# Stack copies begun by kind, and a half tile's quantising that waits for the rounding ahead of it at one later step

## The chip, the cores and the metric
One core of a Trainium2 chip runs the whole program once. The number is the device time of that run in microseconds (us). The kernel before was timed three times: 4260.01, 4261.76 and 4263.86, median 4261.76. A profile is one more execution, recorded by the hardware profiler.

## What is computed
The input x is 8 sequences of 1024 rows of 256 numbers. Four residual blocks follow each other, each on layernorm(x):

```python
x = x + attn_a(layernorm(x))   # 16 equal heads share one 16-wide query = key (no private part), causal
x = x + ffn(layernorm(x))
x = x + attn_b(layernorm(x))   # latents, 16 heads, content 16 + rope 32 wide, causal
x = x + ffn(layernorm(x))

def fp4_quant_dequant(x):      # blocks of 16 along the last dim
    scale = maximum(max(abs(xb)) / 6, 1e-12)
    xn = xb / scale
    return GRID[searchsorted(MID, abs(xn))] * sign(xn) * scale
def ffn(x):                    # 256 -> 704 -> 256; every operand goes through fp4_quant_dequant
    h = silu(q(x) @ q(w_gate).T) * (q(x) @ q(w_up).T)
    return q(h) @ q(w_down).T
```

In attn_b a query head is its content part (16 rows) and its rope part (32 rows), and so is a key head. The kernel keeps the rope and content parts as pairs of f16, a high part and a low part (what the high part lost), and multiplies high by high, high by low and low by high.

## The kernel before, in words
**Phases.** The program is a row of phases. At the end of one, PE, ACT, DVE and POOL drain and report (`phase_end`), and SP, which issues nearly all DMAs, waits for the four reports, clears all semaphores and lets the next phase begin (`close`, lines 544 to 549). Phase 0 loads, phase 1 prepares the weights and runs attn_a of the first sequence, phase 2 its feed-forward alone, phase 3 its latents and the projection of head group 0. Then attn_b runs in groups of four heads, four phases (groups 0 to 3) for each of the 8 sequences, 32 in all. They start at 293.92, 384.48, 494.06, 604.30, 725.70 us and so on. In them attention of one group is the main task, and beside it goes other work, in a static order of planned times:
- group 0: output product of the sequence before, projection of group 1, and the whole second feed-forward of the sequence before (8 tiles)
- group 1: projection of group 2, attn_a of the next sequence
- group 2: projection of group 3, the first 3 tiles of the next sequence's first feed-forward
- group 3: the other 5 tiles, latents, and last the projection of group 0 for the next sequence

For the last sequence (phases 12 to 15) there is no next one, so the last group-3 phase projects nothing. A closing phase runs the last output product and a feed-forward alone. There are therefore eight phases that end with a projection: phase 3 and seven of group 3.

**The stack.** A projection (`project`) makes, first for the query side and then for the key side, a rope part of 128 rows (4 heads x 32) and a content part of 64 rows (4 heads x 16), each in two column halves. For a column half, DVE multiplies by cosine and sine (lines 1674, 1676), POOL adds (712), ACT copies the high rope part (1364, `hi_ready`), and POOL takes the low part (716, `rlo_ready`). For content, ACT copies the high part (1369, `hi_ready` too) and DVE takes the low part (1683, `lo_ready`). Both sides have their own buffers. Attention needs the parts in another layout: a stack of 128 rows for each head, made by copies through device memory in `stack` on SP's queue (lines 570 to 588). For a side it stores the four parts into rope_parts_d and content_parts_d and loads them back rearranged: three rope loads (rows 0 to 31, 32 to 63, 64 to 95) and two content loads (rows 96 to 111, 112 to 127). Before, SP first waits for the low rope part, the last to be ready, and for all four stores together ahead of the first load:

```python
sp.wait_ge(rlo_ready, 2 * (side + 1))      # then two rope stores
sp.wait_ge(lo_ready, 2 * (side + 1))       # then two content stores
sp.wait_ge(spilled, 16 * 4 * (side + 1))   # then three rope loads, two content loads
```

At the end SP waits for all ten loads (`stacked`, line 588). The next group's score steps (line 833), a feed-forward's first tanh behind a projection (1315) and attn_a's first exponential (1289) wait for `stacked` too. In a phase that ends with a projection, `close` comes right behind it.

**The quantising.** `quantise` (lines 1415 to 1441) is seven operations on DVE, in a chain: block maximum of |src| (1421), times a sixth with a floor (1425), reciprocal (1429), the product t1 = src x reciprocal (1432), its exponent bits (1435), the rounding constant t2 (1438), and t1 + t2 (1441). POOL then subtracts t2, which leaves the rounded value (739 for x, 756 for h, `x_rounded` and `h_rounded`), and multiplies it by the scale's two parts (743, 762). The scale itself POOL makes from the block maxima (721 to 724). x is quantised in pairs of tiles (4 a feed-forward), h in half tiles (16). t1 and t2 are one buffer each for x and one each for h, so a new half tile must not overwrite them before POOL has subtracted the one ahead. Before, DVE waits for that ahead of the block maximum (1603, 1625). DVE runs in order, so attention's row maxima (1497) and all else behind such a wait wait as well.

Of the kernel before, what the change touches and what calls it, by code (L numbers as in the profile page):

```python
# [59 lines left out]
class Chain:  # L60
# [10 lines left out]
    def wait(self):  # L71
        self.eng.wait_ge(self.sem, self.n)
# [98 lines left out]
def build(nc, x, wsh, bsh, wv, bv, wo, bo, wkv, gkv, wkd, wvd, wq, wqd, wkr, wqr, wob, wg, wu, wd,  # L171
          cosT, sinT, delta8, sel4, y):
    ctx = ExitStack()
    with ctx:
# [134 lines left out]
        def psem(name):  # L309
            phase_sems.append(sem(name))  # L310
            return phase_sems[-1]
# [48 lines left out]
        x_rounded = psem("x_rounded")  # L360
# [31 lines left out]
        hi_ready = psem("hi_ready")  # L392
        lo_ready = psem("lo_ready")
        rlo_ready = psem("rlo_ready")
        spilled = psem("spilled")
        stacked = psem("stacked")
        extras_in = psem("extras_in")

# [143 lines left out]
        @block.sync  # L542
        def _(sp):
            def close(p):
                sp.wait_ge(arrived, 4)
                sp.sem_clear(range(FIRST_SEM, LAST_SEM + 1))
                sp.sem_clear(arrived)
                sp.sem_clear(released[(p + 1) % 2])
                sp.drain().then_inc(released[p % 2], 1)

            def load(dst, src):
                sp.dma_start(dst, src).then_inc(loaded, 16)

            def load_x(b):
                sp.dma_start(XU[:, :, :], x[bass.ds(b, 1), :, :].rearrange("a (t p) c -> p (a t) c", p=P))\
                  .then_inc(loaded, 16)

            def store_y(b):
                sp.dma_start(y[bass.ds(b, 1), :, :].rearrange("a (t p) c -> p (a t) c", p=P), XV[:, :, :])\
                  .then_inc(stored, 16)  # L560
                sp.wait_ge(stored, 16)

            def extras():

                sp.dma_start(QX[32:96, :], CLQ[:, :]).then_inc(extras_in, 16)
                for s in range(G):
                    sp.dma_start(KX[32 + 16 * s:48 + 16 * s, s, :],
                                 CHK[16 * s:16 * s + 16, :]).then_inc(extras_in, 16)

            def stack(g):  # L570

                for side, dst in ((0, QS[g % 2]), (1, KS[g % 2])):
                    sp.wait_ge(rlo_ready, 2 * (side + 1))
                    for j, part in enumerate((RHI, RLO)):
                        sp.dma_start(rope_parts_d[side, j, :, :], part[side]).then_inc(spilled, 16)
                    sp.wait_ge(lo_ready, 2 * (side + 1))
                    for j, part in enumerate((CHI, CLO)):
                        sp.dma_start(content_parts_d[side, j, :, :], part[side][0:64, :]).then_inc(spilled, 16)  # L580
                    sp.wait_ge(spilled, 16 * 4 * (side + 1))
                    for j, part in enumerate((0, 0, 1) if side == 0 else (0, 1, 0)):
                        sp.dma_start(dst[32 * j:32 * j + 32, :, :], rope_parts_d[side, part, :, :]
                                     .rearrange("(s p) t -> p s t", p=32)).then_inc(stacked, 16)
                    for j, part in enumerate((0, 0) if side == 0 else (0, 1)):
                        sp.dma_start(dst[96 + 16 * j:112 + 16 * j, :, :], content_parts_d[side, part, :, :]
                                     .rearrange("(s p) t -> p s t", p=16)).then_inc(stacked, 16)
                sp.wait_ge(stacked, 16 * STACK_DMAS)

            def group_phase(p, n, old, new, b):  # L590
                extras()
                if n == 1:
                    if old:
                        if XV_PARTS[1]:
                            sp.wait_ge(d_added, len(XV_PARTS[1]))
                        store_y(b - 1)
                    sp.dma_start(XV[:, :, :], XU[:, :, :]).then_inc(moved, 16)
                    sp.wait_ge(moved, 16)
                    if new:
                        load_x(b + 1)  # L600
                if n < 3 or new:
                    stack((n + 1) % 4)
                sp.wait_ge(extras_in, 16 * 5)
                close(p)

            raw = RAWG.rearrange("p (c n) -> p c n", n=C)
            load(raw[:, 0:5, :], wg[0:640, :].rearrange("(c p) n -> p c n", p=P))
            load(raw[0:64, 5, :], wg[640:704, :])
            load(raw[64:128, 5, :], wu[0:64, :])
            load(raw[:, 6:11, :], wu[64:704, :].rearrange("(c p) n -> p c n", p=P))  # L610
            load_x(0)
            load(RAWD.rearrange("p (c n) -> p c n", n=HID), wd.rearrange("(c p) n -> p c n", p=P))
            sp.wait_ge(loaded, 16 * FIRST_LOADS)
            close(0)
            for dst, src in ((WOB[:, :, :], wob),
                             (RAW_WKV.rearrange("p (k n) -> p k n", k=KC), wkv),
                             (RAW_WQ.rearrange("p (k n) -> p k n", k=KC), wq),
                             (RAW_WKR.rearrange("p (k n) -> p k n", k=KC), wkr)):
                load(dst, src.rearrange(KPN, p=P))
            load(RAW_WQR, wqr)  # L620
            load(SEL[:, :], sel4)
            load(RAW_WKD[0:RKV, :], wkd)
            load(RAW_WVD[0:RKV, :], wvd)
            load(RAW_WQD, wqd)
            load(COS[:, :], cosT)
            load(SIN[:, :], sinT)
            load(GKV[0:RKV, :], gkv.rearrange("(p a) -> p a", a=1))
            sp.wait_ge(loaded, 16 * LATER_LOADS)
            close(1)
            close(2)  # L630
            stack(0)
            close(3)
            for n in range(4):
                group_phase(4 + n, n, False, True, 0)
            with sp.Fori(0, (NB - 2) // 2) as turn:
                for n in range(8):
                    group_phase(8 + n, n % 4, True, True, 2 * turn + (1 + n // 4))
            for n in range(4):
                group_phase(12 + n, n, True, False, NB - 1)
            close(16)  # L640
            store_y(NB - 1)
# [738 lines left out]
        def _(dve):  # L1380
# [31 lines left out]
                ve.scalar_tensor_tensor(S8[:, 3, :], MV[:, :, 0], -1.0, S8[:, 1, :], ALU.mult,  # L1412
                                        ALU.mult).then_inc(moments_ready, 1)

            def quantise(src, t1, t2, bm, nb, floor, max_ready, number, done, t0, dt):

                go, wait = chain[0].go, chain[0].wait
                yield t0  # L1420
                ve.tensor_reduce(bm[:, 0, :], blocks(src), AX.X, ALU.max,
                                 apply_absolute_value=True).then_inc(max_ready, 1)
                yield t0 + 0.16 * dt
                dve.wait_ge(max_ready, number)
                go(ve.scalar_tensor_tensor(bm[:, 2, :], bm[:, 0, :], SIXTH_DOWN,
                                           FLOOR[:, floor:floor + 1].broadcast_to([P, nb]), ALU.mult, ALU.max))
                yield t0 + 0.24 * dt
                wait()
                go(ve.reciprocal(bm[:, 2, :], bm[:, 2, :]))
                yield t0 + 0.34 * dt  # L1430
                wait()
                go(ve.tensor_tensor(blocks(t1), blocks(src), spread(bm[:, 2, :], nb), ALU.mult))
                yield t0 + 0.54 * dt
                wait()
                go(ve.tensor_scalar(t2.bitcast(I32), t1.bitcast(I32), EXPONENT, None, ALU.bitwise_and))
                yield t0 + 0.68 * dt
                wait()
                go(ve.tensor_scalar(t2, t2, 1.0, MAGIC, ALU.max, ALU.mult))
                yield t0 + 0.8 * dt
                wait()  # L1440
                ve.tensor_tensor(t1, t1, t2, ALU.add).then_inc(done, 1)  # L1441
# [148 lines left out]
            def ff_chains(xb, tiles, first, alone, t0, k, before):  # L1590
                for t, kind, i in ff_times(tiles, first, alone)[0]:
# [4 lines left out]
                    elif kind == "pair":  # L1596
# [2 lines left out]
                        dve.wait_ge(xn_ready, 2 * i + 2)  # L1599
                        if i == 0 and not alone:  # L1600
                            dve.wait_ge(rlo_ready, 4)
                        if i >= 1:
                            dve.wait_ge(x_rounded, i)
                        if i >= 2:
                            dve.wait_ge(xq_parts, 2 * i - 2)
                        yield from quantise(XNF[:, cols], Q1, Q2, BMX[:, i % 2, :, :], 32, 1, xmax_ready, i + 1, xq_ready,
                                            t0 + k * t, 0.9 * k)
                    elif kind == "h":

                        yield t0 + k * t  # L1610
# [10 lines left out]
                        dve.wait_ge(h_ready, i + 1)  # L1621
                        if i >= 2:
                            dve.wait_ge(hq_parts, 2 * i - 2)
                        if i >= 1:
                            dve.wait_ge(h_rounded, i)
                        yield from quantise(HB, H1, H2, BMH[:, i % 2, :, :], HH // BLK, 1, hmax_ready, i + 1, hq_ready,
                                            t0 + k * (t + 0.26), 0.7 * k)

            def latents(t0, k, before):
                if before:  # L1630
# [98 lines left out]
```

## Time and profile before

| | |
|---|---|
| profiled execution | 4264.92 us, span 4263.2 us |
| busy share of the span | PE 77%, DVE 65%, POOL 41%, ACT 36% |
| chain that ended last | PE 38%, DVE 25%, POOL 13%, issue 11%, ACT 5%, DMA 5% |
| its one DMA line | BIG<-content_parts_d 3% |
| mean granted PE clock | 0.887 of full speed |

PE, DVE, ACT and POOL are the four engines with work, SPq is SP's queue of DMAs. BIG holds the stacks. SC holds the rope and content parts and the buffers of the feed-forward. The chain is followed back from the last instruction: at each step to what released it, or to the instruction before it on its engine. Times within the execution are in us from its start. A phase of groups 0 to 3 starts with SP's issue of QX<-CLQ (line 565), by which the phases are told apart.

### The profile page before, as it was taken

Reading aid. Unit: us, or ns where it says so; the run is one execution under the profiler, and the core shown is the slowest. Engines: PE = TensorE matmul, PEld = TensorE weight load, DVE = VectorE, ACT = ScalarE, POOL = GpSimd, SP = SyncE. Lnnn points to the kernel's source line nnn. Section 1 sums busy time; section 2 is a strip of 40 time slices with the busy share of each in tenths; the row PEclk is TensorE's granted clock in tenths of the full one; section 3 lists DMA queues with packets and bytes.
Section 4 is the critical chain, followed back from the end, with each engine's and each line's share of the span. In section 5 each row is a group of like instructions: output and inputs, shape, how many; then the busy total and the mean of one; then the engine's idle time right before and its main releaser. Section 6 shows DMA issues by size and latency. Waiting matters only on the chain.

```text
span 4263.2 us, 59090 instructions
## 1 busy us (share of the span) xinstructions
PE 3285.9 (77%) x21180; PEld 1745.6 (41%) x21180; DVE 2764.7 (65%) x6518; ACT 1544.9 (36%) x3108; POOL 1729.6 (41%) x2542
## 2 busy tenths in 40 slices
PE   5558877788878887688787887788877778778876
PEld 3323444444434444354343444344443444434324
DVE  6844574956759566585767757486584956759447
ACT  2224333343333433334343333334333343323432
POOL 2621252633526244362444515354252633426216
PEclk8779988998989998799988998889998999879988
DMA  1022101121020210302102111112101121030300
GB/s 62 1 61 68 36 5 38 35 67 38 4 72 1 67 38 3 73 1 67 38 16 59 54 29 26 38 35 67 38 4 49 24 67 38 4 72 1 83 15 11
DMA packets 96894, 160.48 MB, mean 38 GB/s; under 512 B 13904, under 2 KB 33232, under 8 KB 95568
## 3 DMA queue, kind: packets, MB, share of 16 engines
q1 hardware_dynamic: 94704, 155.76, 14.5%
q8 instruction: 172, 2.82, 0.3%
q14 instruction: 130, 1.06, 0.1%
q10 hardware_dynamic: 1888, 0.84, 0.1%
HBM read 81.05 MB, written 58.72 MB: 33 GB/s over the span
## 4 chain that ended last, share of the span: by engine, by line
PE 38%; DVE 25%; POOL 13%; issue 11%; ACT 5%; DMA 5%; SPq 1%; POOLq 0%; ACTq 0%; DVEq 0%; another core or an unknown queue 0%
DVE NM L1497 8%; PE PS L1009 4%; POOL HQ L762 4%; PE PS L1152 4%; PE PS L820 4%; PE PS L855 3%; DMA BIG<-content_parts_d 3%; PE PS L1082 3%; PE PS L856 3%; PE PS L950 2%; POOL SC L756 2%; PE PS L1149 2%; PE PS L838 2%; PE PS L884 2%; PE PS L933 1%
## 5 line engine op out<-in xcount | busy, mean ns | idle before, releaser
L1228 ACT ACTIVATE BIG<-PS 128x512 f32<-128x512 f32 (+3 forms) x1536 | 699.3, 490 | 1027.9 <-PE PS L856 1025.8
L1497 DVE TENSOR_REDUCE NM<-PS 128x1 f32<-128x512 f32 (+3 forms) x1536 | 800.3, 547 | 154.6 <-PE PS L841 107.0
L838 PE MATMUL PS<-BIG 128*128 128x512 f16 (+3 forms) x1536 | 489.6, 352 | 283.9 <-DVE NM L1497 195.2
L855 PE MATMUL PS<-BIG 128*128 128x512 f16 (+3 forms) x1536 | 512.3, 341 | 82.9 <-DVE NM L1497 37.5
L1009 PE MATMUL PS<-WGU_hi,SC 128*128 128x352 f16 x2048 | 500.4, 337 | 66.0 <-DVE SC L1614 45.6
L856 PE MATMUL PS<-QX,KX 128*128 128x512 f16 (+3 forms) x1536 | 509.0, 339 | 0.0
L686 POOL TENSOR_SCALAR_AFFINE_SELECT BIG<-BIG 128x512 f32<-128x512 f32 x256 | 172.5, 675 | 797.1 <-ACT BIG L1228 796.9
L712 POOL TENSOR_TENSOR SC<-SC 128x512 f32<-128x512 f32 x128 | 161.9, 1265 | 732.5 <-DVE SC L1676 732.5
L756 POOL TENSOR_TENSOR SC<-SC 128x352 f16<-128x352 f32 x256 | 238.7, 932 | 364.5 <-DVE SC L1441 354.8
L820 PE MATMUL PS<-BIG,VB 128*32 128x512 f32 (+3 forms) x3072 | 350.8, 531 | 24.9 <-POOL BIG L686 24.9
L838 PEld LDWEIGHTS PS<-BIG 128*128 128x128 f16 x1536 | 150.5, 100 | 533.5 <-DVE NM L1497 379.9
L1322 ACT ACTIVATE SC<-PS 128x768 f16<-128x768 f16 x256 | 207.5, 811 | 338.3 <-PE PS L1064 338.2
L1009 PEld LDWEIGHTS PS<-WGU_hi,SC 128*128 128x128 f16 x2048 | 198.7, 104 | 251.7 <-issue 95.1
L855 PEld LDWEIGHTS PS<-BIG 128*128 128x128 f16 x1536 | 152.7, 100 | 337.3 <-ACT BIG L1228 103.0
L1082 PE MATMUL PS<-WD_hi,SC 128*128 128x256 f16 x1536 | 257.0, 287 | 35.1 <-ACT SC L1322 34.6
L1009 PE MATMUL PS<-WGU_lo,SC 128*128 128x352 f16 x1024 | 259.1, 338 | 0.0
L841 PE MATMUL PS<-TRI,IDB 128*128 128x128 bf16 x1024 | 232.7, 230 | 0.0
L1316 ACT ACTIVATE SC<-PS 128x352 f32<-128x352 f32 x256 | 118.7, 463 | 304.9 <-PE PS L1009 304.1
L1674 DVE TENSOR_TENSOR SC<-PS,COS 128x512 f32<-128x512 f32 x128 | 88.3, 690 | 208.8 <-PE PS L1152 112.0
L762 POOL TENSOR_TENSOR HQ<-SC,BMH 128x352 f16<-128x352 f16 x256 | 209.1, 817 | 0.0
L762 POOL TENSOR_TENSOR HQ<-SC,BMHT 128x352 f16<-128x352 f16 x256 | 200.2, 782 | 20.1
L1082 PEld LDWEIGHTS PS<-WD_hi,SC 128*128 128x128 f16 x1536 | 149.1, 103 | 100.0 <-ACT SC L1322 66.0
(215 smaller groups left out, 6084.4 us busy)
## 6 DMA issues: line engine op xcount, KB each, us to landing
BIG<-rope_parts_d SPq DMA_DIRECT2D x192, 256.0 KB, 3.9
rope_parts_d<-SC SPq DMA_DIRECT2D x128, 256.0 KB, 2.4
BIG<-content_parts_d SPq DMA_DIRECT2D x128, 128.0 KB, 5.6
XU<-n_L_attn_a_hidden_states SPq DMA_DIRECT2D x8, 1024.0 KB, 6.4
content_parts_d<-SC SPq DMA_DIRECT2D x64, 128.0 KB, 2.6
XV<-XU SPq DMA_DIRECT2D x8, 1024.0 KB, 4.7
out_y<-XV SPq DMA_DIRECT2D x8, 1024.0 KB, 4.7
content_parts_d<-CLQ SPq DMA_DIRECT2D x32, 128.0 KB, 2.6
```

Source lines behind the costliest of these rows:

```text
L756: po.tensor_tensor(HV, H1, H2, ALU.subtract).then_inc(h_rounded, 1)
L762: po.tensor_tensor(blocks(HQ[:, i % 2, j, 0:HH]), blocks(HV), spread(scale, HH // BLK), ALU.mult).then_inc(hq_parts, 1)
L820: last = mm(PS[32 * s:32 * s + 32, 3 + c, q0 - 512 * c:512], VB[:, g % 2, kt, s, :], PT[:, n % 2, s, 0:q1 - q0], start=(kt == 0), stop=(kt ...
L838: last = mm(o[:, 0:w], q[:, s, qt * P:(qt + 1) * P], kk[:, s, k0:k1], start=True, stop=not diagonal)
L841: last = mm(o[:, w - P:w], IDB[:, :], TRI[:, :], start=False, stop=True)
L855: mm(o[:, 0:q1 - q0], kk[:, s, kt * P:(kt + 1) * P], q[:, s, q0:q1], start=True, stop=False)
L856: mm(o[:, 0:q1 - q0], KX[:, s, kt * P:(kt + 1) * P], QX[:, q0:q1], start=False, stop=True).then_inc(e_psum, 1)
L1009: last = mm(o[:, 0:HH], XQP[:, xh, at:at + P], WGU[wh][:, k, n0:n0 + HH], start=(n_mm == 0), stop=(n_mm == 5))
L1082: last = mm(o[:, 0:C], HQT[:, half, hh * 384 + j * P:hh * 384 + (j + 1) * P], WD[wh][:, 3 * half + j, :], start=(n_mm == 0), stop=(n_mm == ...
L1228: ac.activation(PT[:, n % 2, s, 0:q1 - q0], ring(u, kind)[:, 0:q1 - q0], ACT.Exp, scale=SCALE_B).then_inc(e_done, 1)
L1322: ac.activation(HQT[:, i % 2, :], ht_bank(i, alone).bitcast(F16)[:, 0:768], ACT.Copy).then_inc(hqt_ready, 1)
L1497: ve.tensor_reduce(out, o[:, 0:k1 - k0], AX.X, ALU.max, negate=True).then_inc(m_done, 1)
```

## The change
`stack` stores and loads by kind. Content stores wait for `lo_ready` alone, the high rope store for `hi_ready`, the low rope store for `rlo_ready`. Each kind counts its landings on its own semaphore, and its loads wait for that alone: first the content loads, then the two loads of the high rope part, last the one of the low rope part. Number, shapes and targets of the copies stay.

In `quantise` the wait for the rounding ahead moves from before the block maximum to before the product that overwrites t1.

```diff
-        spilled = psem("spilled")
+        content_spilled = psem("content_spilled")
+        high_spilled = psem("high_spilled")
+        low_spilled = psem("low_spilled")
...
                 for side, dst in ((0, QS[g % 2]), (1, KS[g % 2])):
-                    sp.wait_ge(rlo_ready, 2 * (side + 1))
-                    for j, part in enumerate((RHI, RLO)):
-                        sp.dma_start(rope_parts_d[side, j, :, :], part[side]).then_inc(spilled, 16)
+                    def rows(j, part):
+                        sp.dma_start(dst[32 * j:32 * j + 32, :, :], rope_parts_d[side, part, :, :]
+                                     .rearrange("(s p) t -> p s t", p=32)).then_inc(stacked, 16)
+
                     sp.wait_ge(lo_ready, 2 * (side + 1))
                     for j, part in enumerate((CHI, CLO)):
-                        sp.dma_start(content_parts_d[side, j, :, :], part[side][0:64, :]).then_inc(spilled, 16)
-                    sp.wait_ge(spilled, 16 * 4 * (side + 1))
-                    for j, part in enumerate((0, 0, 1) if side == 0 else (0, 1, 0)):
-                        sp.dma_start(dst[32 * j:32 * j + 32, :, :], rope_parts_d[side, part, :, :]
-                                     .rearrange("(s p) t -> p s t", p=32)).then_inc(stacked, 16)
+                        sp.dma_start(content_parts_d[side, j, :, :], part[side][0:64, :]).then_inc(content_spilled, 16)
+                    sp.wait_ge(hi_ready, 4 * (side + 1))
+                    sp.dma_start(rope_parts_d[side, 0, :, :], RHI[side]).then_inc(high_spilled, 16)
+                    sp.wait_ge(rlo_ready, 2 * (side + 1))
+                    sp.dma_start(rope_parts_d[side, 1, :, :], RLO[side]).then_inc(low_spilled, 16)
+                    sp.wait_ge(content_spilled, 16 * 2 * (side + 1))
                     for j, part in enumerate((0, 0) if side == 0 else (0, 1)):
                         sp.dma_start(dst[96 + 16 * j:112 + 16 * j, :, :], content_parts_d[side, part, :, :]
                                      .rearrange("(s p) t -> p s t", p=16)).then_inc(stacked, 16)
+                    sp.wait_ge(high_spilled, 16 * (side + 1))
+                    for j in (0, 1) if side == 0 else (0, 2):
+                        rows(j, 0)
+                    sp.wait_ge(low_spilled, 16 * (side + 1))
+                    rows(2 if side == 0 else 1, 1)
                 sp.wait_ge(stacked, 16 * STACK_DMAS)
...
-            def quantise(src, t1, t2, bm, nb, floor, max_ready, number, done, t0, dt):
+            def quantise(src, t1, t2, bm, nb, floor, max_ready, number, done, t0, dt, rounded=None):
...
                 wait()
+                if rounded is not None:
+                    dve.wait_ge(*rounded)
                 go(ve.tensor_tensor(blocks(t1), blocks(src), spread(bm[:, 2, :], nb), ALU.mult))
...
-                        if i >= 1:
-                            dve.wait_ge(x_rounded, i)
...
-                                            t0 + k * t, 0.9 * k)
+                                            t0 + k * t, 0.9 * k, (x_rounded, i) if i >= 1 else None)
...
-                        if i >= 1:
-                            dve.wait_ge(h_rounded, i)
...
-                                            t0 + k * (t + 0.26), 0.7 * k)
+                                            t0 + k * (t + 0.26), 0.7 * k, (h_rounded, i) if i >= 1 else None)
```

## Rows read from the trace of the kernel before

**Rows 1.** SP's own waits: line, releaser: us in total, times, longest.
```profile
SPq L546 <- DMA BIG<-content_parts_d: 45.4, 32, 5.8
```
**Rows 2.** SP's queue in time: start, us, line, copy, count; three phase ends.
```profile
280.59 0.82 SPq L577 DMA_DIRECT2D rope_parts_d<-SC  x2
...
285.75 1.27 SPq L583 DMA_DIRECT2D BIG<-rope_parts_d  x3
...
293.92 0.48 SPq L565 DMA_DIRECT2D QX<-CLQ  x1
...
708.73 1.28 SPq L583 DMA_DIRECT2D BIG<-rope_parts_d  x3
...
713.86 0.81 SPq L577 DMA_DIRECT2D rope_parts_d<-SC  x2
...
718.05 1.27 SPq L583 DMA_DIRECT2D BIG<-rope_parts_d  x3
...
725.70 0.50 SPq L565 DMA_DIRECT2D QX<-CLQ  x1
...
3768.79 0.81 SPq L577 DMA_DIRECT2D rope_parts_d<-SC  x2
...
3772.75 1.28 SPq L583 DMA_DIRECT2D BIG<-rope_parts_d  x3
...
3781.76 0.49 SPq L565 DMA_DIRECT2D QX<-CLQ  x1
```
**Rows 3.** Engines in time at the first group-3 end: start, us.
```profile
702.74 0.68 DVE L1683 SCALAR_TENSOR_TENSOR CLQ<-PS,SC 64x512 f16<-64x512 f32 x1 [1.53 <-ACT SC L1369]
...
711.00 0.68 DVE L1683 SCALAR_TENSOR_TENSOR SC<-PS,CHK 64x512 f16<-64x512 f32 x1 [0.42 <-ACT CHK L1369]
...
712.67 1.16 POOL L716 TENSOR_TENSOR SC<-SC 128x512 f16<-128x512 f32 x1 [0.74 <-ACT SC L1364]
...
720.09 0.42 DVE L1517 TENSOR_TENSOR AO<-PS,RD 128x256 f32<-128x256 f32 x1
```
**Rows 4.** In time: a phase that the engines end.
```profile
383.49 0.42 DVE L1517 TENSOR_TENSOR AO<-PS,RD 128x256 f32<-128x256 f32 x1
...
384.48 0.49 SPq L565 DMA_DIRECT2D QX<-CLQ  x1
```
**Rows 5.** Windows: us, busy of five engines, then PEclk, DMA share, GB/s.
```profile
719.00:719.50 0.50, 0.50 (x6) 0.39 (x4) 0.29 (x2) 0.00 (x0) 0.00 (x0) 1.00 0.94 180
719.50:720.00 0.50, 0.12 (x2) 0.00 (x0) 0.50 (x2) 0.00 (x0) 0.00 (x0) 1.00 0.94 348
...
720.50:721.00 0.50, 0.00 (x0) 0.00 (x0) 0.01 (x1) 0.00 (x0) 0.00 (x0) 0.60 1.10 197
...
723.00:723.50 0.50, 0.00 (x0) 0.00 (x0) 0.00 (x0) 0.00 (x0) 0.00 (x0) 0.50 0.97 107
723.50:724.00 0.50, 0.00 (x0) 0.00 (x0) 0.00 (x0) 0.00 (x0) 0.00 (x0) 0.50 0.48 82
```
**Rows 6.** DMA issues of the page: KB each, median us to landing.
```profile
BIG<-rope_parts_d SPq DMA_DIRECT2D x192, 256.0 KB, 3.9
...
content_parts_d<-SC SPq DMA_DIRECT2D x64, 128.0 KB, 2.6
```
**Rows 7.** Groups by shape: busy us, mean ns | idle before, releasers.
```profile
L1316 ACT ACTIVATE SC<-PS 128x352 f32<-128x352 f32 x256 | 118.7, 463 | 304.9 <-PE PS L1009 304.1 <-DMA BIG<-content_parts_d 0.2
...
L1421 DVE TENSOR_REDUCE BMH<-SC 128x22 f32<-128x352 f32 x256 | 132.3, 517 | 6.0
```
**Rows 8.** Line 1421: ns min/median/max; what DVE waited for (us, times).
```profile
L1421 DVE TENSOR_REDUCE BMX<-XN x64: 674/680/687, 119.7 to 4194.9; 128x32 f32<-128x512 f32 x64
...
  POOL SC L739: 19.1, 16
```
**Rows 9.** DVE in time: a group-0 phase, a group-2 phase.
```profile
774.62 0.69 DVE L1421 TENSOR_REDUCE BMX<-XN 128x32 f32<-128x512 f32 x1 [0.85 <-POOL SC L739]
...
1047.84 0.52 DVE L1614 SCALAR_TENSOR_TENSOR SC<-SC,PS 128x352 f32<-128x352 f32 x1 [2.53 <-ACT SC L1316]
```

## The prediction
> **What bounds the kernel now.** I began with the page's chain of waits: no engine holds it alone (PE 38%, DVE 25%, POOL 13%), but one DMA line stands in it, the load of the stacks from content_parts_d, with 3%. SP's own waits say where: SP waited 45.4 us for that load ahead of the phase barrier (line 546), 32 times, at most 5.8 us [rows 1]. The reader should see that 45.4 us is not spread over 32 phases. Eight ends carry it: the phase of the first projection and the seven group-3 phases that still project (8 x 5.4 = 43 us); in the others the stack is in place long before.
>
> One end, read in order of time on SP's queue and the engines [rows 2, 3]: the last content half is written by DVE at 711.68 (711.00 + 0.68), the last high rope half by ACT just ahead of POOL's start at 712.67, the last low rope half by POOL at 713.83. Only then does SP store anything of the key side, at 713.86. Its first load is issued at 718.05, 4.19 us later, and the next phase starts at 725.70, 11.84 us later. The engines were done at 720.51 [rows 3]. Where the engines end a phase, the next one starts 0.57 us after DVE's last write (383.91 to 384.48) [rows 4]; here it would be 721.08. So this end has 4.62 us that only the DMAs cost.
>
> Over the seven group-3 ends (first and last shown in [rows 2]) the way from the first store to the next phase is 11.84, 11.62, 12.36, 12.58, 12.80, 11.92 and 12.97 us, mean 12.30; from the first store to the first load mean 4.07; so from the first load to the next phase 8.23. In the first projection phase these are 13.33, 5.16 and 8.17.
>
> The half-microsecond windows of the first end tell what the 8.23 us are: the loads' bytes flow from 719.0 to 724.0, in ten windows whose rates sum to 1.05 MB, which is the whole stack of a side (three rope loads of 256 KB and two content loads of 128 KB), with the DMA engines full (share 0.94 to 1.21) until 723.5 (five of the ten shown in [rows 5], the first and the last among them). The burst is limited by rate, not by latency: about 1 us from issue to first bytes, 4.8 us of flow, 1.4 us to the landing, 0.4 us for the barrier.
>
> **Part 1, the copies by kind.** Nothing is removed: still four stores and five loads a side, some 0.43 us of SP's time each. Three waits a side become six, each a few hundredths on a queue that idles. What moves is when the stores and loads of the last side start.
>
> Content stores wait for lo_ready: issued at 711.70 and about 712.2. A content store lands 2.6 us after its issue [rows 6], so at 714.8. High store: at 712.7, landed before that load turn comes. Low store: at 713.86 as before. SP's turns are then: content loads from 714.8 (0.9 us), high loads from 715.75 (0.9 us), and the low load at about 716.7, when its store has landed (713.86 + 2.6 = 716.5). First load: 0.95 us after the old first store, where it was 4.19 (4.07 in the mean). SP is free by then. The query side moves ahead likewise: its content is written at 703.42 [rows 3], so its first load moves from 708.73 [rows 2] to about 706.5, its last turn ends at about 708.8, and its burst, 4.8 us of flow from 707.5 on, is over near 712.3, ahead of the key side's stores.
>
> I let the burst last what it lasted, 8.23 us from first load to next phase, since its bytes are the same. Next start: 0.95 + 8.23 = 9.18 us, against 12.30: 3.12 us less. Seven ends: 21.8 us. The first projection phase has nothing beside its stores, and the query side's burst delayed them more: its content is written 2.5 us ahead, the first load comes at about +0.75, the next phase at 0.75 + 8.17 = 8.9 against 13.33: 4.3 us, 1 for 1. Sum 26.1 us.
>
> Bounds for one end. From above: the engines, 6.65 + 0.57 = 7.22 us after the old first store, so 12.30 - 7.22 = 5.08 us. From below: loads that flow one after another, three of 256 KB at 197 GB/s and two of 128 KB at 107 GB/s [rows 5], 4.0 + 2.45 = 6.4 us for 4.8; and the low store, now in their midst, another 0.75 us at 348 GB/s: 3.12 - 1.6 - 0.75 = 0.8 us. I take 3.12 as nearest to rows of this very burst, and keep 0.8 and 5.1 for the range.
>
> The rows show 197 GB/s while loads to 32 partitions flow and 107 or less in the tail, where content loads to 16 partitions flow [rows 5]. The Trainium skill (SBUF — State Buffer, Door 1: The DMA port swizzle) says that the rate of a transfer follows from the SBUF ports that its partitions reach, 189 GB/s for partitions 0 to 31 and 104 for 0 to 15; the trace agrees. By that rule alone, no two loads side by side, an estimate for the burst is 4.2 + 2.5 = 6.7 us and the gain of an end 1.2 us. The rule speaks against the change, as the slow content loads now stand first.
>
> In the other phases the loads come earlier too and nobody waits: the score matmuls' waits list no DMA, and tanh waited 0.2 us for the stack in all its 256 turns [rows 7]. I count 0.
>
> **Part 2, the moved wait.** It lets DVE's block maximum, the floor and the reciprocal run ahead of POOL's rounding of the tile before. For the 256 half tiles of h, DVE idled 6.0 us in all ahead of the maximum, 0.02 us each, a bare issue gap [rows 7]: 0. For x, the rounding cost 19.1 us, 16 times [rows 8], always at pair 1: 1.5 us in each of nine feed-forwards and about 0.85 us in the seven of group-0 phases. In a feed-forward of a group-2 phase DVE waits again, 2.53 us for tanh, right behind pair 1 [rows 9]; the maxima done earlier only lengthen that. The two stand-alone ones have the same wait. So nine of sixteen give 0. In group 0, DVE has work without a gap behind the wait (0.85 us at 774.62 [rows 9]): at most 7 x 0.85 = 6 us, at least 0, as DVE has idle patches further on; I take half, 3 us. What DVE does in the freed time lies beside POOL's subtraction; the maximum takes 674 to 687 ns in all 64 turns, beside POOL or not [rows 8]. Behind the multiply that now waits are attention's maxima, but three operations and an attention maximum come first, over 2 us, and the rounding ends after 0.85.
>
> **Sum.** 26.1 + 3 = 29.1 us. The profiled execution took 4264.9 us (span 4263.2 and 1.7 around it): 4235.8. It lies 3.2 us over the median of the runs, 4261.8, so 4232.6; I say 4233.
>
> **Rivals.**
> *Loads side by side: more.* If neighbours in the new order overlap better (348 GB/s was reached for half a microsecond) the engines set the ends: 7 x 5.08 = 35.6, and in the first phase, with its last load issued at +2.9 and landing after 3.9 [rows 6], 6.8 + 0.4 against 13.33: 6.1. With 3 from part 2: 44.7 us, 4217. For it: two neighbouring loads of the key side go to partitions 0 to 31 and 64 to 95, no longer to 0 to 31 and 32 to 63. Against it: five loads are still one MB on full DMA engines. PE's clock belongs here: it fell to 0.60 at 720.5 and was 0.50 then [rows 5]; a shorter pause may spare some of it; I count 0.
> *Loads in a row: less.* The bound from below: 0.8 x 7, 2.0 in the first phase (4.3 - 2.3), 3 from part 2: 10.6 us; about 4251. With the low store hidden, 7 x 1.5 + 2.7 + 3 = 16.2, 4246. Against it: the old burst also held both kinds and took 4.8.
> *It doesn't take.* SP is one queue in order: if it were still at the query side's low part when the key side's content is ready, stores would start at rlo as before. By my turns it is 2.9 us early (708.8 against 711.7). Time 4259 to 4262.
> *Slower.* The slow content loads at the head hold every rope load behind them. It decides where the burst grows from 8.23 by more than 3.12 us; from there each microsecond costs 8 us over the ends, and in group-2 phases, where tanh just meets the stack today [rows 7], up to 7 more. At 4 us longer, 8 x 0.9 + 7 x 0.5 = 10.7 us: 4272. No window shows a rate that low.
>
> **Chances.** Forecast (gain 20 to 37 us) 0.64; more 0.13; less 0.15; doesn't take 0.05; slower 0.03. A measurement of this kernel tells 0.2%, 8.5 us, from no change. Faster: 0.64 + 0.13 + 0.14 = 0.91; same 0.06; slower 0.03. The range runs from the engine bound, 4216, into the less case, 4248.
>
> **What would show it.** SP's wait for content_parts_d ahead of the barrier, 45.4 us, falls to 15 to 20, with the last load now the low rope's. First load of an end 0.9 to 1.2 us after the low store; next phase 8.7 to 9.6 us after it. The rows of POOL L739 ahead of DVE's maximum, 19.1 us, vanish; the waits for tanh behind them grow by about 1 us each in group 2. I am wrong if the burst takes much over or under 8.2 us, if the first load doesn't move, or if group-0 phases lose what the ends gain.

## The result and the profile after

The changed kernel took 4233.54 us (median of 4 runs, 4227.12 to 4237.88), the kernel before beside it 4262.81 (4 runs). The ratio is 0.9929, 95% interval 0.9912 to 0.9946: faster by 29.3 us, where 28.8 was forecast. The experiments show that this agreement hides misses that cancel.

The page of the profile after: engines' busy time, then the chain that ended last, by engine and by line. The execution took 4235.02 us, its span is 4233.2 us, the mean granted PE clock 0.893.

```profile
PE 3280.7 (77%) x21180; PEld 1743.7 (41%) x21180; DVE 2777.2 (66%) x6518; ACT 1543.4 (36%) x3108; POOL 1729.4 (41%) x2542
...
PE 38%; DVE 27%; POOL 12%; issue 11%; ACT 5%; DMA 5%; SPq 1%; POOLq 0%; ACTq 0%; DVEq 0%; another core or an unknown queue 0%
DVE NM L1508 8%; PE PS L1018 4%; POOL HQ L771 4%; PE PS L1161 4%; PE PS L829 4%; PE PS L864 3%; DMA BIG<-rope_parts_d 3%; PE PS L1091 3%; PE PS L865 2%; PE PS L959 2%; POOL SC L765 2%; PE PS L1158 2%; PE PS L847 2%; PE PS L893 2%; PE PS L1168 2%
```

The DMA line of the chain is now the last rope load instead of a content load, still 3%. DVE is busy 12.5 us longer (2764.7 before) for the same 6518 instructions.

SP's own waits after, ahead of the barrier; columns as in [rows 1], line 546 has become 548:

```profile
SPq L548 <- DMA BIG<-rope_parts_d: 19.1, 32, 5.1
```

45.4 us have become 19.1. The first group-3 end after, SP's queue in time (583, 585 and 587 store, 590 and 578 load, 567 is the next phase), then DVE's last write and PE's first matmul of the next phase; to be held against [rows 2, 3]:

```profile
706.29 0.45 SPq L583 DMA_DIRECT2D content_parts_d<-CHK  x1
706.78 0.60 SPq L583 DMA_DIRECT2D content_parts_d<-SC  x1
707.42 0.58 SPq L585 DMA_DIRECT2D rope_parts_d<-SC  x1
708.43 0.34 SPq L587 DMA_DIRECT2D rope_parts_d<-SC  x1
709.34 0.80 SPq L590 DMA_DIRECT2D BIG<-content_parts_d  x2
710.18 1.37 SPq L578 DMA_DIRECT2D BIG<-rope_parts_d  x3
717.17 0.50 SPq L567 DMA_DIRECT2D QX<-CLQ  x1
```

```profile
714.65 0.42 DVE L1528 TENSOR_TENSOR AO<-PS,RD 128x256 f32<-128x256 f32 x1
...
717.16 0.22 PE L847 MATMUL PS<-BIG 128*128 128x128 f16 x1 [2.96 <-SPq L551]
```

The first load starts 0.91 us behind the low store (708.43 to 709.34), where it was 4.19, and the next phase 8.74 us behind it, where it was 11.84. The times of before are counted from the first of the two rope stores, which likewise goes out as soon as the low part is ready; the low store itself came 0.38 us behind it. The engines are done at 715.07, so the loads still end the phase. Half-microsecond windows of that burst, columns as in [rows 5]:

```profile
711.00:711.50 0.50, 0.34 (x8) 0.00 (x0) 0.00 (x0) 0.08 (x1) 0.35 (x1) 1.00 1.20 213
711.50:712.00 0.50, 0.16 (x8) 0.16 (x8) 0.00 (x0) 0.00 (x0) 0.28 (x1) 1.00 1.10 156
712.00:712.50 0.50, 0.27 (x8) 0.00 (x0) 0.00 (x0) 0.17 (x1) 0.00 (x0) 1.00 1.02 135
...
714.50:715.00 0.50, 0.00 (x0) 0.00 (x0) 0.47 (x2) 0.00 (x0) 0.00 (x0) 1.00 1.00 229
715.00:715.50 0.50, 0.00 (x0) 0.00 (x0) 0.08 (x1) 0.00 (x0) 0.00 (x0) 1.00 0.82 168
715.50:716.00 0.50, 0.00 (x0) 0.00 (x0) 0.00 (x0) 0.00 (x0) 0.00 (x0) 1.00 0.18 33
```

The slow windows (156 and 135 GB/s) now stand in the middle. The last two with bytes run at 168 and 33, where [rows 5] have 107 and 82, so the tail carries as much as before.

Over the seven group-3 ends the way from the low store to the next phase is 8.60 us in the mean (8.02 to 8.99) against 12.30, of which 0.88 to the first load and 7.72 from there, against 8.23. The end shown is the one of the seven whose way from the first load is no shorter (7.83 against 7.65). In the first projection phase the way from the low store is 8.43 against 13.33. So the ends gave 7 x 3.70 + 4.90 = 30.8 us.

### The profile page after: what moved, and what is told of

It is laid out like the page before. It is cut to its first block, busy times and chain, and to the rows that moved or that the text cites. A ratio compares the mean times of both kernels' runs of the same rounds, so it can differ in the third digit from the quotient of the medians.

```text
span 4233.2 us, 59332 instructions
## 1 busy us (share of the span) xinstructions
PE 3280.7 (77%) x21180; PEld 1743.7 (41%) x21180; DVE 2777.2 (66%) x6518; ACT 1543.4 (36%) x3108; POOL 1729.4 (41%) x2542
## 4 chain that ended last, share of the span: by engine, by line
PE 38%; DVE 27%; POOL 12%; issue 11%; ACT 5%; DMA 5%; SPq 1%; POOLq 0%; ACTq 0%; DVEq 0%; another core or an unknown queue 0%
DVE NM L1508 8%; PE PS L1018 4%; POOL HQ L771 4%; PE PS L1161 4%; PE PS L829 4%; PE PS L864 3%; DMA BIG<-rope_parts_d 3%; PE PS L1091 3%; PE PS L865 2%; PE PS L959 2%; POOL SC L765 2%; PE PS L1158 2%; PE PS L847 2%; PE PS L893 2%; PE PS L1168 2%
## 5 line engine op out<-in xcount | busy, mean ns | idle before, releaser
L1018 PE MATMUL PS<-WGU_hi,SC 128*128 128x352 f16 x2048 | 491.9, 332 | 66.7 <-DVE SC L1623 46.4
```

The lines of the kernel that those rows point to most:

```text
L1018: last = mm(o[:, 0:HH], XQP[:, xh, at:at + P], WGU[wh][:, k, n0:n0 + HH], start=(n_mm == 0), stop=(n_mm == 5))
```

## The experiments

Times are medians; a ratio is to the kernel before in the same set of runs. "Ends" are the seven group-3 ends of the profiled execution, in the mean, from the store that waits for the key side's low rope part (before, the first of the two rope stores) to the next phase. The diffs of 1, 2, 5 and 6 are against the changed kernel, the others against the copies alone.

**1. Copies by kind alone**

```diff
 the new stack() and its three semaphores
-the wait moved into quantise()
```

> The stack copies by kind, alone; the quantising waits as before. Theory (the ends carry it): all of the gain is here, 27 to 33 us less than before, with the eight phase ends at 8.6 us from the low store to the next phase as in the changed kernel (12.3 before). Rival (the moved wait has its share, 3 us and up to 6): 23 to 27 us less, the rest missing.

4231.93 us, ratio 0.9918 (0.9905 to 0.9932): 33.6 us faster, ends 8.54. The copies by themselves give at least all that the whole change gives.

**2. The moved wait alone**

```diff
-the new stack() and its three semaphores
 the wait moved into quantise()
```

> The moved wait in the quantising, alone; the copies as before. Theory: nothing that can be told, 0 to 3 us less, though DVE's 19.1 us of waiting for POOL's subtraction vanish. Rival (the prediction's term): 3 to 6 us less, in the group-0 phases. Second rival (DVE's operations now lie beside POOL's and lengthen): 2 to 8 us more.

4270.97 us, ratio 1.0016 (1.0007 to 1.0025): 5.4 us slower by the medians, not 3 faster.

**3. Copies by kind for the closing stacks only**

```diff
+                if g == 0:   # the stack that ends a phase
                     the new loop over the sides
+                else:
+                    the old loop over the sides
```

> The copies by kind only for the stack of group 0, which is made at the eight ends; in all other phases the copies as before; the quantising as before. The prediction's step (other phases count nothing): the same time as e1 within 1 us. Theory after reading the two traces (the score matmuls of the last sequence's two phases with nothing but attention and a projection waited 2 us each for the stack): 3 to 6 us more than e1.

4239.22 us, ratio 0.9939 (0.9925 to 0.9953): 26.3 us faster, ends 8.64. The step of the ends stands. The 7.3 us up to experiment 1 (the intervals overlap) are then the other phases, for which the prediction had 0. There the trace of before holds a row that the prediction missed, among PE's waits (us in total, times, longest):

```profile
PE PS L838 <- DMA BIG<-content_parts_d: 5.5, 2, 3.1
```

The two waits are in the second and the third phase of the last sequence, which have no feed-forward and no attn_a beside the attention. These phases are 70.0 and 69.5 us long before, 66.1 and 67.0 after: 6.4 us. With the closing stacks alone they stay at 69.2 and 69.9.

**4. Stores by kind, all loads behind all four stores as before**

```diff
-sp.wait_ge(content_spilled, ...); two content loads; sp.wait_ge(high_spilled, ...); two high loads; ...
+sp.wait_ge(spilled, 16 * 4 * (side + 1)); three rope loads; two content loads
```

> The stores by kind, as early as in the change, but the loads as before: all five behind all four stores, rope first, content last; the quantising as before. Theory (the end follows from the first load, then a burst of about 8 us): first load 2.6 us after the low store instead of 0.9, next phase 10.3 to 10.9 us after it, 10 to 17 us less than before in all. Rival (early stores are what counts, since they clear the DMA engines, and the loads' order is free): the same as e1, 27 us or more.

4261.48 us, ratio 0.9991 (0.9982 to 1.0001). The end is 11.32 us instead of 12.30, so earlier stores alone give 1 us an end. SP's queue at its first end (581 the low store, 584 and 587 the loads, 565 the next phase):

```profile
710.81 0.34 SPq L581 DMA_DIRECT2D rope_parts_d<-SC  x1
714.18 1.27 SPq L584 DMA_DIRECT2D BIG<-rope_parts_d  x3
...
721.71 0.50 SPq L565 DMA_DIRECT2D QX<-CLQ  x1
```

The low store takes 3.37 us to land, and all loads wait for it. What the change removes is this landing: its content and high loads run through it.

**5 and 6. The moved wait split**, both with the new copies: 5 has it for x alone, 6 for h alone (for the other, quantise is no longer handed it).

```diff
                         if i >= 1:                      # 5
+                            dve.wait_ge(h_rounded, i)   # back ahead of the maximum
...
                         if i >= 1:                      # 6
+                            dve.wait_ge(x_rounded, i)
```

> The changed kernel with the old place of the wait for the h tiles: only x's multiply waits late. No h tile is quantised late, and group-3 phases hold h tiles alone. Theory A, the clock: a group-3 phase lasts as long as the pattern of PE's granted clock in it makes it, and the few tenths by which the phase starts earlier or later choose the pattern; the wait itself costs nothing. Then the seven group-0 phases keep their 3 us or more of gain against copies alone (1115.0 to 1112 or less), and the seven group-3 phases lie anywhere between 825 and 833 us by their mix of patterns; the time is 4225 to 4237 us. Theory W, the wait: the h operations that now run beside POOL's subtraction are longer and push the last feed-forward tile of a group-3 phase. Then, with h as before, group 3 goes back to the 826 us of copies alone, the last feed-forward add stands at 56.2 us in two or three of the seven phases again, and the time is 4226 to 4229 us.

> The changed kernel with the old place of the wait for the x tiles: only h's multiply waits late. Theory W (the wait costs in group 3): group-3 phases as in the changed kernel, 831 us in sum, the last feed-forward add at 57.6 us in nearly all, group 0 as with copies alone (1115 us); the time is 4236 to 4240 us. Theory A (the clock's pattern): group-3 phases of one pattern have the same length as in copies alone, whatever the wait, and their sum is between 825 and 833 us; the time is 4230 to 4240 us. The prediction's own step had 0 for h: 4232 us.

x alone 4230.70, ratio 0.9917 (0.9904 to 0.9931); h alone 4232.16, ratio 0.9919 (0.9906 to 0.9933); without either 0.9918. Neither half gains or costs anything that these runs tell. The seven group-0 phases with a feed-forward sum to 1195.7 us with x alone and 1193.8 with the copies alone, so the 3 us that theory A granted x are not there. With both halves they sum to 1190.4 in the changed kernel and 1187.1 in experiment 2, and in the nine executions without the moved wait to 1191.4 to 1197.5: some gain there by both halves together is neither shown nor excluded by these sums.

Why x alone gives nothing is seen on DVE in the first group-0 phase with a feed-forward. In the changed kernel (1452 ends tile pair 0, 1430, 1443 and 1452 belong to pair 1, 1508 is an attention maximum, 1512 the end of the maxima), and POOL beside it:

```profile
763.27 0.68 DVE L1452 TENSOR_TENSOR SC<-SC 128x512 f32<-128x512 f32 x1
...
764.47 0.68 DVE L1430 TENSOR_REDUCE BMX<-XN 128x32 f32<-128x512 f32 x1
...
766.92 1.06 DVE L1443 TENSOR_TENSOR SC<-XN,BMX 128x512 f32<-128x512 f32 x1
...
769.62 0.68 DVE L1452 TENSOR_TENSOR SC<-SC 128x512 f32<-128x512 f32 x1
...
772.11 0.69 DVE L1508 TENSOR_REDUCE NM<-PS 128x1 f32<-128x512 f32 x1 [0.74 <-PE PS L847]
...
774.55 0.17 DVE L1512 TENSOR_TENSOR NM<-NM 128x16 f32<-128x16 f32 x1
```

```profile
766.38 1.05 POOL L752 TENSOR_TENSOR SC<-SC,BMX 128x512 f16<-128x512 f16 x1
```

And with the copies alone (1450, 1430, 1441 and 1510 are the same operations):

```profile
764.86 0.68 DVE L1450 TENSOR_TENSOR SC<-SC 128x512 f32<-128x512 f32 x1
...
766.99 0.69 DVE L1430 TENSOR_REDUCE BMX<-XN 128x32 f32<-128x512 f32 x1 [0.85 <-POOL SC L748]
...
769.51 0.68 DVE L1441 TENSOR_TENSOR SC<-XN,BMX 128x512 f32<-128x512 f32 x1
...
771.83 0.68 DVE L1450 TENSOR_TENSOR SC<-SC 128x512 f32<-128x512 f32 x1
...
776.11 0.17 DVE L1510 TENSOR_TENSOR NM<-NM 128x16 f32<-128x16 f32 x1
```

From the end operation of pair 0, the maximum of pair 1 starts 1.20 us later instead of 2.13, pair 1 ends 6.35 us later instead of 6.97, and the maxima are through 11.28 us later instead of 11.25. Of the 0.85 us that the wait cost, 0.38 went to the longer product (1.06 for 0.68), and the rest stood on DVE again as a wait for PE's score matmul. So it is in all seven such phases: pair 1 ends at 6.35 or 6.36 against 6.97 or 6.98, while DVE's waits for PE in the stretch, 0.20 to 0.61 us with the copies alone, are 0.88 to 1.35 us, and the maxima are through after 11.36 us in the mean against 11.30. PE's granted clock in the stretch is 0.58 to 0.61 in both kernels, for the most part the lower of its two levels (1.2 GHz).

The group-3 phases differ between these kernels too. The changed kernel's seven sum to 831.0 us, copies alone 826.2, x alone 827.4, h alone 827.2. Windows of a group-3 phase of the changed kernel (start 598.50, length 118.7 us) and of one of h alone (start 2112.71, 116.4 us), columns as in [rows 5]; in each the first row is the stretch from 52 to 84 us after the start, the others are a fall and a rise of the granted clock in it:

```profile
650.50:682.50 32.00, 20.74 (x134) 12.03 (x134) 10.19 (x41) 12.71 (x26) 1.70 (x3) 0.68 0.00 1
...
659.50:660.50 1.00, 0.00 (x0) 0.00 (x0) 0.62 (x4) 0.24 (x1) 0.00 (x0) 0.65 0.00 0
...
676.50:677.50 1.00, 1.00 (x5) 0.45 (x4) 0.00 (x0) 0.36 (x1) 0.00 (x0) 0.82 0.00 0
```

```profile
2164.71:2196.71 32.00, 19.64 (x149) 12.05 (x150) 11.18 (x44) 13.40 (x27) 1.90 (x3) 0.78 0.00 1
...
2175.71:2176.71 1.00, 0.62 (x4) 0.33 (x4) 0.00 (x0) 0.78 (x3) 0.00 (x0) 0.69 0.06 16
...
2185.71:2186.71 1.00, 1.00 (x16) 0.60 (x17) 0.00 (x0) 0.46 (x1) 0.00 (x0) 0.70 0.00 0
```

The work is the same, and PE stands idle ahead of either fall. In the changed kernel the clock falls to 0.50 (1.2 GHz) near 61 us after the start, still in the pause, and is back at 1.00 near 78. In h alone it falls near 63, when PE has work again, and is back near 74. So some 17 us at half rate stand against some 10, the least of h alone's seven; its others, 117.4 to 119.4 us long, have some 14. Over the 28 group-3 phases of the four kernels, the 12 whose mean from 52 to 84 us is 0.73 or more last 117.6 us in the mean, the 16 with less 118.8. The changed kernel has none of the first kind, copies alone 5, x alone 3, h alone 4. Both kinds come with and without h's moved wait, so theory W as put, with 831 us for h alone, falls. But the kernels with both halves (the changed one and experiment 2) have 12 of their 14 phases under 0.73, those with one half 7 of 14, and the nine without 17 of 63. So the moved wait may still choose the pattern; with one execution of each kernel this is not shown. That the clock is what lengthens these phases is argued from this agreement; no run sets the clock alone.

**7. No loads of the key side at the seven group-3 ends** (copies alone otherwise; that part of the computation is left out)

```diff
+                    if bare and side == 1:
+                        continue            # ahead of the five loads
```

> Copies alone, and at the seven group-3 ends the key side's five loads are left out (that part of the computation is missing), so the phase ends with the engines and the stores. Theory E (at these ends the loads are late and the engines are next): the next phase starts 7.2 us behind the low store, as the prediction's bound from above has it, where copies alone has 8.5; seven times 1.3 is 9 us, and the time 4223 us. Theory N (the next phase gains nothing by it, as PE's clock is down at the seam or the next phase's first load waits): the seam gets shorter and group 0 longer by the same; 4230 to 4233 us.

4213.77 us, ratio 0.9875 (0.9860 to 0.9890), ends 7.40. Its first end:

```profile
708.41 0.34 SPq L587 DMA_DIRECT2D rope_parts_d<-SC  x1
715.76 0.50 SPq L567 DMA_DIRECT2D QX<-CLQ  x1
```

The engines' floor is 7.2 to 7.7 us, as the bound from above had it (7.22). The loads still cost 8.54 - 7.40 = 1.14 us an end, 8.0 us in all. The rest of the 18 us is not at the ends: group-1 and group-2 phases, where the stacks are loaded as before, sum to 1516.4 us, with copies alone to 1527.6, and with h alone, which has its loads, to 1516.9.

**8 and 9. The key side in column halves at the closing stacks.** 8 waits for the first half's landing before it stores the second; 9 stores the second half first.

```diff
 store content, high, low of half 0
-load content, high of half 0            # 8
 store content, high of half 1
+load content, high of half 0            # 9
 store low of half 1; the other loads
```

> Copies alone, and in the eight closing stacks the key side is stored and loaded in two halves of its columns, each as soon as it is written (eight stores, ten loads). Theory R (the burst is bound by the rate of the bytes): half of the bytes flow 2 us and more ahead, so the next phase starts 7.2 to 7.6 us behind the low store of the last half instead of 8.5, eight times 1.1 is 9 us: 4222 to 4226 us. Theory L (it is bound by turns on the queue and by the fixed time of a transfer): ten loads of half the size need twice the turns, 9 us instead of 4.5 on one queue, and the last load starts later: 8.5 us or more, 4232 to 4240 us.

> Copies alone, with the key side of the eight closing stacks in column halves as before, but no load of the first half ahead of a store of the second: content and high stores of the second half go out when written, then the first half's loads, the last low store, the rest. Theory Q (the halves lost because the one queue waited for the first half's landing while the second half's parts lay ready): the last low store keeps its old place, as with copies alone, half of the bytes flow in the pause ahead of it, and the next phase comes 7.2 to 7.6 us behind it instead of 8.5; eight times 1.1 is 9 us off 4232: 4221 to 4226 us. Theory L (twice the turns and half-sized transfers cost by themselves): 8.5 us or more behind it, 4232 to 4242 us.

8 took 4238.98 us, ratio 0.9934 (0.9921 to 0.9948); 9 took 4227.55, ratio 0.9913 (0.9899 to 0.9928). SP's queue of 8 (587 content stores, 595 low stores, 606 content loads):

```profile
710.28 0.60 SPq L587 DMA_DIRECT2D content_parts_d<-SC  x1
...
715.27 0.79 SPq L606 DMA_DIRECT2D BIG<-content_parts_d  x2
...
717.05 0.45 SPq L587 DMA_DIRECT2D content_parts_d<-CHK  x1
```

The half store issued at 710.28 is landed at 715.27, 5 us later, for it runs beside the query side's loads (their last issue ends at 709.74); the second half's parts wait in SP's queue until 717.05. In 9 the last low store still comes 1.5 to 1.9 us late at all seven ends, behind the wait for the first half, so from the second half's content store to the next phase the mean is 10.95 us, with copies alone 10.69. Nothing is gained by halves: the floor is 1.1 us away and one queue in order uses it up. The three best ends of 9 take 10.0 to 10.1 us, so theory L is right about the turns; that halved transfers cost by themselves is not shown.

**10 and 11. The order of the loads** (copies alone otherwise): 10 exchanges the two sides' patterns, so that the key side's high loads go to partitions 0 to 31 and 32 to 63; 11 has the high loads ahead of the content loads.

```diff
-for j in (0, 1) if side == 0 else (0, 2):     # 10
+for j in (0, 2) if side == 0 else (0, 1):
...
-two content loads, then two high loads        # 11
+two high loads, then two content loads
```

> Copies alone, with the two sides' patterns exchanged (query high, low, high; key high, high, low), so that the key side's two high loads go to partitions 0 to 31 and 32 to 63 next to each other in the queue, as in the kernel before, and the low load to 64 to 95. Theory P (the burst of 7.7 us instead of the predicted 8.2 comes from neighbouring loads that reach different partitions): the burst is 8.2 us again, the ends lose 8 times 0.5, 4 us: 4236 us. Theory O (it comes from the order of the kinds, the slow content loads no longer alone at the tail): 7.7 us as before, 4232 us.

> Copies alone, with the two high rope loads ahead of the two content loads, still behind the low store. Theory O (content loads to 16 partitions are the slow ones, and early they share the engines with the rope loads): with the content loads second the tail is slower, the burst 8.0 to 8.5 us, the ends lose 2 to 6 us: 4234 to 4238 us. Theory S (the order is of no account, the bytes are): 7.7 us, 4232 us. By the step that feared the slow content loads at the head, the burst would be shorter, 7.2 us, and the time 4228 us.

10: 4228.95 us, ratio 0.9924 (0.9912 to 0.9937), 7.97 us from first load to next phase. 11: 4231.84, ratio 0.9929 (0.9915 to 0.9942), 7.60 us, but the first load comes 1.78 us behind the low store instead of 0.88, since it waits for the high store. Copies alone has 7.65. So theory P has a part: neighbours to different partitions give 0.3 us, and each of the seven ends is that way round against the copies alone. Whether the content loads go ahead of the high loads or behind them is of no account (7.65 and 7.60). What they cost at the tail is not separated: experiment 4, which has them last, takes 8.04, but its rope loads are neighbours as in 10, and no store runs within its burst. No order is told from another by the time.

## Why the prediction was right, and where it was not

- **First load 0.95 us behind the low store:** 0.88. Right, and experiment 4 shows that starting loads through the low store's landing is the change's gain.
- **Burst unchanged at 8.23 us:** 7.72. Off by 0.5 us an end. Experiment 10 puts 0.3 of it down to neighbouring loads that go to different partitions, the reason that the rival "loads side by side" had named; the rest is not separated. The feared slow content loads at the head cost nothing that experiment 11 shows. By the Trainium skill (SBUF — State Buffer, Door 1: The DMA port swizzle), added up load after load, the flow was 6.7 us by estimate. The traces have 5.2 at the end shown (about 710.5 to 715.7) and 4.8 there before: loads ran side by side in both, and the measurement decides.
- **Ends 26.1 us:** 30.8 in the profile, 4.7 more than counted, most of it from the shorter burst. Experiment 3 has 30.5 in its profile and 26.3 (20 to 32 by the interval) in its time. The mechanism is right, the size low.
- **PE's clock at the ends, counted 0:** in the 5 us ahead of the next phase the granted clock was 0.50 at six of the seven ends (0.74 at the other) and is 1.00 at six now (0.87). In the first 5 us of the next phase it was 0.50 to 0.60 and is 0.50 to 0.66, so little came back.
- **"In the other phases ... nobody waits":** wrong. The group of [rows 7] lists tanh's releasers, but PE's own row with two waits of 5.5 us in all was there to be read (its other DMA row, 14.1 us for KX, is not the stack's). Those two phases gave 6.4 us.
- **Part 2, 3 us:** wrong. Half of an upper bound was taken "as DVE has idle patches further on"; behind pair 1 DVE waits for PE's score matmuls instead, and these waits take the whole. By the times it is 0 within some 9 us with the new copies. With the old ones the moved wait is 5.4 us slower; in its profiled execution, 0.9 us over that of the kernel before, the group-0 phases of the first seven sequences gained 8.2 us and the group-3 phases lost 7.8. Why its runs lose 5.4 in the median stays open; the slower kind of group-3 phase is a candidate.
- **DVE's freed time beside POOL "takes 674 to 687 ns":** true of the maximum alone. With it, later operations moved under POOL's: x's product went from 880 to 938 ns in the mean, its exponent bits from 573 to 687.
- **What would show it:** SP's wait 19.1 us (15 to 20 said), POOL's rows ahead of the maximum gone. The waits for tanh in group-2 phases grew from 18.4 to 24.3 us, 0.84 a phase, as said (about 1). Next phase 8.02 to 8.99 us behind the low store, three of seven under the 8.7 to 9.6 said.

That the total came out as forecast is in part luck, for misses cancel. The ends and the two phases of the last sequence gained 30.8 + 6.4 = 37.2 us, where 29.1 had been counted with part 2; between the two profiled executions 29.9 came out. Group-3 phases hold most of the difference: their ends gave 25.9 us, yet they sum to 849.9 us before and 831.0 after, 18.9 less. All seven now run in the slower pattern of PE's clock (six of seven were at 0.73 or more before); that this is the cause is argued, not shown.

## What to carry to other kernels

Where a copy goes out and comes back, let each piece's load wait for its own store alone: the landing of the last store is then hidden behind the others' loads. Before a stall is counted as a gain, find the next wait of the same engine in the trace; if another engine's result stands there, the gain may be nothing, as here. And read the waits of every engine that uses a buffer, per phase, before a phase is counted at 0.

## What the runs showed of the hardware

A store issued behind a burst of loads lands late. In the median of the changed kernel's page a store of these parts lands after 2.3 to 2.6 us; behind the query side's loads the load that waits for it started only after 3.37 us in experiment 4 and 5.0 us in experiment 8, where the store is half the size.

DVE's product of two SBUF operands took 1.06 us where POOL's product ran from 766.38 to 767.43, and 0.68 in the row of the copies alone. The Trainium skill (SBUF — State Buffer, SBUF: two separate sides) says that a DVE operation with two SBUF inputs waits out a GpSimd operation that reads SBUF and began before it. The rows agree: begun at 766.92, it ends 0.55 us behind POOL's. All 64 products of x in the changed kernel begin beside a POOL operation, and each ends 0.52 to 0.60 us behind it.
